# Casting sixteen expert weight matrices in whole row blocks or in column quarters: a two-layer kernel on eight cores

**Profiler page.** The page is one execution under the profiler, slowest core; times in us unless marked ns, Lnnn a source line. Parts: engine busy times, 40 slices in busy tenths (PEclk is TensorE's granted clock), DMA queues, the critical chain, the costliest instruction groups (busy, mean ns, idle before and its releaser), DMA issues.

```text
span 2370.0 us, 55903 instructions; the slowest of 8 cores (2317.7 to 2370.0 us)
## 1 busy us (share of the span) xinstructions
PE 2036.8 (86%) x20778; PEld 1284.1 (54%) x20778; DVE 934.7 (39%) x2111; ACT 1479.4 (62%) x1567; POOL 765.2 (32%) x849
## 2 busy tenths in 40 slices
PE   0225999989988999946899989999999999999999
PEld 0223444444444544523666666666676766666667
DVE  3335444434311213258544434544433333333323
ACT  1444333323312222256289988989999999999984
POOL 2342222200124444432245334443323222222224
PEclk9999999999989999979999999999999999999999
DMA  9665899997969678678411332233116123221236
GB/s 194 224 223 98 108 144 154 161 164 143 192 231 290 200 258 232 223 226 280 134 53 53 97 98 61 75 102 91 60 55 155 56 91 91 82 73 44 75 112 202
DMA packets 148435, 332.09 MB, mean 140 GB/s; under 512 B 25462, under 2 KB 74614, under 8 KB 144204
## 3 DMA queue, kind: packets, MB, share of 16 engines
q0 software_dynamic: 36144, 127.29, 26.4%
q1 hardware_dynamic: 100652, 180.50, 24.9%
q10 hardware_dynamic: 11376, 20.71, 2.4%
HBM read 394.72 MB, written 117.25 MB: 216 GB/s over the span
## 4 chain that ended last, share of the span: by engine, by line
PE 74%; DMA 11%; DVE 5%; ACT 3%; issue 3%; DVEq 2%; SPq 1%; another core or an unknown queue 1%; POOL 0%; ACTq 0%; POOLq 0%
PE pbH L1411 11%; PE pbH L1357 11%; PE pbH L1425 10%; PE pbH L812 9%; DMA xt<-x 7%; PE pbH L1387 5%; PE pbH L1396 5%; PE pbH L628 5%; PE pbH L598 5%; PE pbH L639 4%; DMA wsl<-wb,widx 4%; PE pbH L1383 2%; PE pbH L643 2%; PE pbH L1361 1%; PE pbH L797 1%
## 5 line engine op out<-in xcount | busy, mean ns | idle before, releaser
L1486 ACT ACTIVATE sexp<-pbH,ebs 128x1024 bf16<-128x1024 f32 x1024 | 1068.9, 1117 | 80.6 <-PE pbH L1411 59.3
L1425 PE MATMUL pbH<-va,sexp 128*128 128x65 bf16 x8192 | 336.3, 194 | 16.5 <-DVE att L1566 14.2
L1425 PEld LDWEIGHTS pbH<-va,sexp 128*128 128x128 bf16 x8192 | 316.1, 98 | 31.4 <-issue 21.6
L1411 PE MATMUL pbH<-qx,kx 64*128 64x512 bf16 x2048 | 316.6, 384 | 18.6 <-ACT sexp L1486 17.3
L812 PE MATMUL pbH<-wsl,xgT 128*128 128x512 bf16 x1264 | 291.3, 384 | 20.1 <-DMA wsl<-wb,widx 16.1
L1357 PE MATMUL pbH<-xn,wqk_b 128*128 128x256 bf16 x2048 | 266.6, 274 | 3.7 <-SPq L268 2.2
L827 ACT CAST yb<-pbH 128x1024 bf16<-128x1024 f32 x79 | 80.0, 1013 | 290.0 <-PE pbH L812 284.2
L1357 PEld LDWEIGHTS pbH<-xn,wqk_b 128*128 128x128 bf16 x2048 | 182.7, 97 | 128.3 <-issue 109.3
L1231 POOL TENSOR_TENSOR sqs<-kx 128x256 bf16<-128x256 bf16 x128 | 78.9, 616 | 412.5 <-DVE kx L1505 409.9
L812 PEld LDWEIGHTS pbH<-wsl,xgT 128*128 128x128 bf16 x1264 | 121.4, 99 | 157.1 <-issue 29.7
L696 ACT ACTIVATE sg<-pbH 128x1024 bf16<-128x1024 f32 x64 | 65.6, 1025 | 187.7 <-PE pbH L628 187.7
(11 more groups left out here) (227 smaller groups left out, 2866.2 us busy)
## 6 DMA issues: line engine op xcount, KB each, us to landing
xt<-x SPq DMA_DIRECT2D x64, 512.0 KB
wb<-Wr POOLq DMA_DIRECT2D x16, 2048.0 KB
yd<-yb ACTq DMA_DIRECT2D x79, 256.0 KB
x1d<-xt SPq DMA_DIRECT2D x32, 512.0 KB
xr<-x1f SPq DMA_DIRECT2D x64, 256.0 KB
out<-xo SPq DMA_DIRECT2D x64, 256.0 KB, 2.3
ohl<-wqkv SPq DMA_DIRECT2D x40, 256.0 KB
x1p<-x1d SPq DMA_DIRECT2D x18, 512.0 KB
```

Source lines behind the costliest of these rows:

```text
L1411: m = e.matmul(out=K.pb[2 * (t % 3) + half][:], lhsT=K.kx[rows, u % 2, lay, jb * 128:(jb + 1) * 128], rhs=K.qx[rows, u % 2, lay, c * TC:(c ...
L1425: m = e.matmul(out=K.pb[6][:, i * 66:i * 66 + 65], lhsT=K.sexp[:, t % 4, half * 512 + i * 128:half * 512 + (i + 1) * 128], rhs=K.va[:, (u ...
L1486: e.activation(out=K.sexp[:, t % 4, :], in_=K.pbH[t % 3][:, 0:1024], func=AF.Exp, bias=K.ebs[:, u % 2, 4 * h + c:4 * h + c + 1]).then_inc( ...
```

**Timings so far.**

| what | value |
|---|---|
| median of the runs | 2385.51 us |
| the profiled execution's own time | 2371.6 us |
| its span on the slowest core (core 6) | 2370.0 us |
| spans of cores 0 to 7 | 2341.7, 2325.0, 2317.7, 2358.2, 2359.0, 2341.9, 2370.0, 2359.0 us |
| PE busy, share of the span | 86% |
| last cast issued; first weight load `wsl<-wb` issued (core 6) | 614.72 us; 636.85 us |
| longest waits for `xt<-x` on core 3's chain, 400 to 700 us | 35.83 us, 28.72 us, 16.13 us |
| last wait for `xt<-x` on core 4's and core 7's chains | 24.99 us, 24.23 us |
| issue to landing of another cast of 2048 KB, rows of 1024 elements (`wo_b<-wout`, in the attention stage) | 19.1 us |

**Task.**

```python
# layer 0
xn = _layernorm(x)
x = x + fast_weight_attention(xn) + moe(xn)
# moe: top-2 of 16 experts, Wr is [16, 1024, 1024] in float32
g_topk = sum(one_hot(topk_idx, 16) * topk_vals[..., None], axis=-2)
xe = einsum('bsd,eod->bseo', u, Wr) + br
routed = einsum('bse,bseo->bso', g_topk, xe)
shared = (einsum('bsd,eod->bso', u, Ws) + sum(bs, axis=0)) / 2
moe = u + routed + shared
# layer 1
xn = _layernorm(x)
x = x + softmax_attention(xn) + ternary_linear(xn)
```

**Modification.** Each cast still moves one matrix, 128 rows of 8192 elements, from `Wr` to `wb`. Before, both sides were described as 512 rows of 2048 elements, which follow each other in memory without a gap. Now they are described as four column quarters, each of 128 rows of 2048 elements that lie 8192 elements apart. The content of `wb`, the number of DMAs, their order and all waits stay.

```diff
         else:
             e.wait_ge(K.p_tk, 4 * ch - 2)
-        e.dma_start(out=K.wb[tok(x), :].rearrange("p (a b) -> (p a) b", b=2048), in_=K.Wr[tok(x), :].rearrange("p (a b) -> (p a) b", b=2048)).then_inc(K.wcast, 16)
+        e.dma_start(out=K.wb[tok(x), :].rearrange("p (a b) -> a p b", b=2048), in_=K.Wr[tok(x), :].rearrange("p (a b) -> a p b", b=2048)).then_inc(K.wcast, 16)
```

**Predicted.** TensorE was taken to set the pace in layer 0. The first x wait (9 us) and the last (2 us) took about 11 us off 2370.0; from a middle of some 2380 us that gave 2370 us, range 2351 to 2391 us.

**Outcome.** Run time went up by 2.2%.

The changed kernel took 2441.21 us (median of 4 runs, 2428.06 to 2466.41) beside 2383.73 us for the kernel before: a ratio of 1.0219 with a 95% interval of 1.0171 to 1.0267. It is slower by about 2%, where a small gain was forecast. In some executions the cores of one die show a lower granted clock and take longer; the ratios here leave these out, and the last experiment, with one execution left of four, has none.

What follows compares the result with a forecast made beforehand.

Steps and rivals of the forecast that it cites:

- a cast packet in column quarters writes 4 KB: Layer 0 casts: packets shrink from 26 KB, about 2.7 us of engine time, to 4 KB, 0.42 us by size.
- the silent one behind every term: Layer 0 casts, unstated: rows of a cast in quarters stay spread over all engines; only packet length changes.
- the first of the two waits for a load of x: Layer 0 chain at 492 us, 25.41 us long: said to go, worth 63.0 less 54.0, or 9 us.
- a load of x would need about 6 us: Layer 0, x tile of 512 KB beside a cast: about 6 us with 4 KB cast packets.
- The sum behind it: x load beside a cast before the change: 8 x (2.7 + 0.29), or 24 us, if engines take queues in turn.
- the 11 us that were forecast: Core 6, slowest: loses about 11 us of 2370.0 and ends near 2359, from both x waits.
- the last wait for x, beside the weight loads: Chain at 651 us, 20.71 us long, after all casts landed: 2 us shorter, as stores and load ahead clear sooner.
- The way to the slower side: Last cast, first weight loads: short packets cost more per byte, landing some 8 us later, expert blocks slip, about 2393 us.

Runs made afterwards that it cites:

- the last experiment: Against the kernel before: casts as 2048 rows of 512 elements, outermost dimension 16, 2048 data packets per cast; one comparable execution 2392.44 us, no ratio.

**Why the prediction was wrong.**

The main cause: in column quarters the outermost dimension of both access patterns is 4, and each cast ran on only 4 of the core's 16 DMA engines. Alone it moved about 55 GB/s, where a cast on all 16 moved 104 GB/s. With only the walk changed, so that the outermost dimension was 16 and the packets stayed 4 KB, the kernel took 0.991 of the time before instead of 1.022; with 8 it took 0.996. The Trainium skill states the rule in "DMA: Bandwidth & Descriptors", section "Why a DMA increments its semaphore by 16 and not by 1": the number of engines is the largest one up to 16 that divides the size of the slowest dimension that isn't 1, on both sides. The traces agree: the extra small packets are 24576, 8192 and 0 for an outermost 4, 8 and 16, as many as (16 - k) idle engines x 512/k rows x 16 casts give. With four engines and packets of 16 KB the kernel took 1.035 of the time before. How the four engines lead to late casts is shown only in part: two casts at a time moved 111 GB/s, more than the 78 GB/s of 2 x 2.1 MB in a chunk of 54 us, and GpSimd stood 109.1 us before two casts for a reason that the profile doesn't name.

Point by point:

- That a cast packet in column quarters writes 4 KB: right. The 4 KB packets are there, 512 for each cast.
- The step that failed is the silent one behind every term: that a cast in quarters still has its rows spread over all engines, so that only the length of a packet changes. I read the diff as 512 rows in another order, and did not ask what the order of the dimensions decides. The rows lay on 4 engines, and the last cast took 61 us from issue to landing instead of 22 us.
- That the first of the two waits for a load of x goes, worth 9 us: wrong. A wait of 20.07 us for x stood on the chain at 449.9 us, and from 528 us until the expert blocks began TensorE stood for 51.9 us, against 10.9 us in the like stretch before. The scatters, 64 small indexed writes from which the tokens of each expert are later looked up, share the casts' queue. They came late, SyncE waited for them for 66.8 us before it stored the 21st tile, and the loads of x stood behind. With that wait moved behind the last tile the ratio was still 1.015; the last cast landed 73 us after its issue all the same.
- That a load of x would need about 6 us was mis-sized also where its premise held. With 4 KB packets on 16 engines the loads on the chain still took 18 to 21 us, in three chunks besides the last wait. The sum behind it, eight rows that each wait for one cast packet, gave 24 us for the load of 25.41 us; but a cast had only 64 packets of 32 KB, four for each engine, and four turns give 13 us (an estimate, 4 x 2.7 + 8 x 0.29). So that match was luck, and taking turns does not explain these waits. What shrank was SyncE's wait for earlier stores of x, from 52.6 to 84.9 us a core to 11.6 to 23.5 us. Short cast packets on 16 engines gained 0.9%, near twice the 11 us that were forecast; as the waits that should go did not, this gain doesn't bear out the forecast's reason, and where it arises is not shown.
- That the last wait for x, beside the weight loads, gets 2 us shorter: with short packets on 16 engines it was 21.06 us, before 20.71 us, so the 2 us did not come.
- The way to the slower side was that short packets cost more per byte, so that the last cast lands 8 us later and the first weight loads with it. It had the right place, but its reason is not what made the changed kernel slow. Short packets do cost the engines more per byte: one cast alone on 16 engines moved 104 GB/s, with packets of 32 KB 169 GB/s, and the last cast took 28.9 us instead of 22.1 us. Yet with 16 engines the whole kernel was no slower for it. The start of the expert blocks moved by 48.0 us in the changed kernel, not 8.

**What to carry to other kernels.**

Before the dimensions of a DMA's access pattern are reordered, look at the outermost one: here 4 confined the transfer to 4 of 16 engines, and putting a 16 there kept the short packets and all the engines. To see it in a profile, look for stretches where a large transfer is alone and the DMA share stands at a simple fraction, and for a jump in packets of a few bytes. A slow DMA that is off the critical path by itself can still set the time through what shares its queue, here the scatters that a load loop waited for (66.8 us).

**What the runs showed that I had not expected.**

- Engines that a GpSimd cast does not use are not left empty: by the counts, each gets a packet of 4 bytes for every data packet of a busy one. GpSimd's issue of a cast grows with the number of packets: 0.55 us with 64 packets of 32 KB, 0.69 us with 512 packets, 0.90 us with 1024, 1.19 us with 2048.
- Two casts on four engines each moved 111 GB/s, about what one cast on 16 engines moved (104 GB/s) while it kept all 16 busy for 98.5% of the time. A 4 KB packet took about 0.63 us there (240 us of engine time at 98.5% over 374 packets), twice the 0.30 us that 55 GB/s on four engines come to. With short packets a cast seems held by something other than the number of engines once eight are at work; what that is was not tried. It depends on the packets, as 16 engines moved 169 GB/s with packets of 32 KB.
- Breaking up the joined packets of 32 KB, on 16 engines, gave 0.9%, though each cast alone got slower. SyncE waited less for its stores of x (11.6 to 23.5 us a core instead of 52.6 to 84.9 us); that this wait was the cost is not shown, as it was as short in the changed kernel (13.9 to 21.3 us).
